# Mamba convolution reads its input from PSUM, with the bias added there by TensorE

**Trace summary.** The page is one execution under the profiler, slowest core; times in us unless marked ns, Lnnn a source line. Parts: engine busy times, 40 slices in busy tenths (PEclk is TensorE's granted clock), DMA queues, the critical chain, the costliest instruction groups (busy, mean ns, idle before and its releaser), DMA issues.

```text
span 2633.4 us, 37625 instructions
## 1 busy us (share of the span) xinstructions
PE 2283.4 (87%) x14094; PEld 1290.3 (49%) x14138; DVE 1785.7 (68%) x2366; ACT 1730.1 (66%) x3437; POOL 1032.5 (39%) x577
## 2 busy tenths in 40 slices
PE   4887999989888798988988889898898878989889
PEld 2554545552455454655245545455425554545542
DVE  4577979654468697976346779796535677879743
ACT  2556959467455695946845579694584547778657
POOL 0001838533200293853410039394250004848515
PEclk9999999899999899999999989998999998989899
DMA  7000101003100010100400001010040001001013
GB/s 210 9 1 17 49 17 41 17 9 109 42 9 1 17 49 17 48 9 9 124 26 9 1 25 41 25 41 9 13 128 10 1 1 33 32 25 40 9 37 105
DMA packets 46226, 93.21 MB, mean 35 GB/s; under 512 B 9808, under 2 KB 27856, under 8 KB 46032
## 3 DMA queue, kind: packets, MB, share of 16 engines
q1 hardware_dynamic: 43856, 88.56, 11.1%
q10 hardware_dynamic: 2176, 2.10, 0.2%
HBM read 87.22 MB, written 3.41 MB: 34 GB/s over the span
## 4 chain that ended last, share of the span: by engine, by line
PE 55%; DVE 14%; issue 14%; ACT 9%; POOL 7%; DMA 0%; SPq 0%; POOLq 0%; DVEq 0%; ACTq 0%
PE ps L1544 17%; PE ps L1538 8%; POOL region L518 5%; PE ps L1357 4%; PE ps L1374 4%; PE ps L1270 4%; PE ps L1389 3%; PE ps L1257 2%; ACT region L607 2%; PE ps L1298 2%; DVE region L920 2%; DVE region L936 2%; PE ps L1576 1%; PE ps L1491 1%; DVE stats L868 1%
## 5 line engine op out<-in xcount | busy, mean ns | idle before, releaser
L1538 PEld LDWEIGHTS ps<-ident,region 128*128 128x128 f32 x1920 | 248.4, 146 | 278.5 <-issue 228.7
L709 ACT ACTIVATE region<-region,small 128x510 f32<-128x510 f32 x512 | 367.8, 718 | 16.0 <-DVE xT L1146 9.2
L462 POOL TENSOR_TENSOR rstd<-var_eps,minus_half 128x2 f32<-128x2 f32 x56 | 41.9, 748 | 801.0 <-DVE var_eps L879 699.8
L717 ACT ACTIVATE region<-region 128x512 f32<-128x512 f32 x480 | 338.1, 707 | 0.3
L1146 DVE TENSOR_TENSOR_SCAN region<-region,ps 128x512 f32<-128x512 f32 x256 | 312.3, 1220 | 21.1 <-ACT region L709 3.0
L1538 PE MATMUL ps<-ident,region 128*128 128x128 f32 x1920 | 297.3, 281 | 31.8 <-ACT region L717 31.8
L504 POOL TENSOR_TENSOR region<-region 128x1024 f32<-128x1024 f32 x128 | 302.9, 2367 | 47.0 <-DVE region L1146 46.7
L607 ACT ACTIVATE region<-ps,region 128x256 f32<-128x256 f32 (+1 forms) x512 | 221.8, 445 | 139.2 <-DVE region L920 122.2
L1374 PE MATMUL ps<-ident,region 128*128 128x128 f32 x1408 | 206.2, 292 | 72.3 <-ACT region L591 26.2
L1544 PE MATMUL ps<-region,ident 128*128 128x512 f32 x512 | 263.9, 603 | 0.0
L518 POOL TENSOR_TENSOR region<-region 128x512 f32<-128x512 f32 x120 | 152.0, 1275 | 240.3 <-DVE region L1200 240.3
(11 more groups left out here) (238 smaller groups left out, 4300.3 us busy)
## 6 DMA issues: line engine op xcount, KB each, us to landing
region<-c_dram SPq DMA_DIRECT2D x64, 512.0 KB, 3.7
region<-gates_dram SPq DMA_DIRECT2D x256, 128.0 KB, 2.8
ctx_in<-in_ctx SPq DMA_DIRECT2D x8, 256.0 KB, 3.3
x_in<-in_x SPq DMA_DIRECT2D x8, 256.0 KB, 3.0
w_in<-in_inT SPq DMA_DIRECT2D x2, 1024.0 KB, 10.1
mask_in<-in_mask SPq DMA_DIRECT2D x8, 256.0 KB, 3.0
side<-in_side SPq DMA_DIRECT2D x8, 256.0 KB, 2.9
out<-x ACTq DMA_DIRECT2D x8, 256.0 KB, 2.3
```

The source lines that it names most:

```text
L709: actv.activation(dA[:, p % 2, :].rearrange("p (g t) -> p g t", g=PAIR)[:, :, 1:], delta[:, m, :].rearrange("p (g t) -> p g t", g=PAIR)[:, ...
L717: actv.activation(buT[n % 2][:, tt, :], duT[:, tt, :], ACT.Copy, scale=bT[:, tt, n:n + 1])\
L1538: ins = pe.transpose(ps[:, BU_BANK + q % 4, of(0, tt)], buT[n % 2][:, tt, m * P:(m + 1) * P], ident[:])
```

**Timings so far.**

- time, median of 3 runs: 2636.32 us
- time of the profiled execution: 2635.27 us
- its span in the profile: 2633.4 us
- TensorE busy, share of the span: 87%
- VectorE / ScalarE / GpSimd busy: 68% / 66% / 39%
- mean granted TensorE clock: 0.951
- chain that ended last: TensorE: 55%
- chain: VectorE / issue / ScalarE / GpSimd: 14% / 14% / 9% / 7%

**Task.**

```python
def mamba_block(x, Wi, bi, cw, cb, Wx, Wdt, bdt, A_log, D, Wo, bo, dt_rank, n):
    xr = x @ Wi.T + bi                       # 256 -> 2 * 512 features
    xs, res = jnp.split(xr, 2, axis=-1)
    xs = depthwise_conv1d(jnp.swapaxes(xs, 1, 2), cw, cb)      # 5 taps along the tokens
    xs = jax.nn.silu(jnp.swapaxes(xs, 1, 2))
    x_dbl = xs @ Wx.T
    dlt, B, C = jnp.split(x_dbl, [dt_rank, dt_rank + n], axis=-1)
    delta = jax.nn.softplus(dlt @ Wdt.T + bdt)
    y = selective_scan(xs, delta, -jnp.exp(A_log), B, C, D)
    y = y * jax.nn.silu(res)
    return y @ Wo.T + bo
```

**Change tried.** The in-projection's bias of the convolution half is added in PSUM by a bf16 product of three rows, so four more bias rows are loaded and split at set-up. ScalarE's copy of the convolution tiles to SBUF is gone; its taps and VectorE's read PSUM. The gate tiles go to banks 4 to 7. The x-projection (bank 4) waits for the first gate tile's activation, and the filler products behind it for all four.

```diff
-BIAS_ROWS = ["L0_xattn_bv", "L0_xattn_bo", "L1_xattn_bv", "L1_xattn_bo", "out_b0", "out_b1", "L1_ffn_bo"]
+BIAS_ROWS = ["L0_xattn_bv", "L0_xattn_bo", "L1_xattn_bv", "L1_xattn_bo", "out_b0", "out_b1", "L1_ffn_bo",
+             "in_b00", "in_b01", "in_b10", "in_b11"]
+BIAS_IN = 7
...
-        bias_parts = sb("bias_parts", [P, 2, D], BF16)
+        bias_parts = sb("bias_parts", [P, 3, D], BF16)
...
-            for i in range(8):
+            for i in range(12):
                 r = 32 * (i % 4)
-                load(bias_rows[r:r + 32, i // 4, :], a[BIAS_ROWS[min(i, 6)]].partition_broadcast(32), "bias_loaded")
+                load(bias_rows[r:r + 32, i // 4, :], a[BIAS_ROWS[min(i, 10)]].partition_broadcast(32), "bias_loaded")
...
                     for m in range(DT):
                         actv.wait_ge(sem["in_ps"], 2 * DT * l + m + 1)
-                        actv.activation(xp[:, m, :], ps[:, m, :], ACT.Identity, bias=b_in[l][:, m:m + 1])\
-                            .then_inc(sem["in_sb"], 1)
-
-                        actv.wait_ge(sem["in_sb"], DT * l + m + 1)
-                        actv.activation(xs[:, m, :], xp[:, m, :], ACT.Identity, scale=conv5_w[l][:, m, 2:3],
+                        actv.activation(xs[:, m, :], ps[:, m, :], ACT.Identity, scale=conv5_w[l][:, m, 2:3],
                                         bias=conv5_b[l][:, m:m + 1]).then_inc(sem["conv5_mid"], 1)
                         if m >= 1:
-                            actv.activation(last_tap[m - 1], xp[:, m, :], ACT.Copy, scale=conv5_w[l][:, m, 4:5])\
+                            actv.activation(last_tap[m - 1], ps[:, m, :], ACT.Copy, scale=conv5_w[l][:, m, 4:5])\
                                 .then_inc(sem["last_tap_ready"], 1)
                     for m in range(DT):
                         actv.wait_ge(sem["in_ps"], 2 * DT * l + DT + m + 1)
-                        actv.activation(gate_res[:, m, :], ps[:, m, :], ACT.Silu,
+                        actv.activation(gate_res[:, m, :], ps[:, 4 + m, :], ACT.Silu,
...
-                        o, u = rows(xs[:, m, :]), rows(xp[:, m, :])
+                        o, u = rows(xs[:, m, :]), rows(ps[:, m, :])
...
                     def project_in(m):
+                        if m < DT:
+                            i = BIAS_IN + 2 * l + m // 2
+                            b0, cut = 32 * (i % 4), slice((m % 2) * P, (m % 2 + 1) * P)
+                            pe.matmul(ps[:, m, :].rearrange("p (a b) -> p a b", b=P), bias_parts[b0:b0 + 3, i // 4, cut],
+                                      ones_bf[b0:b0 + 3, :].unsqueeze(1).to_broadcast([3, 4, P]), start=True, stop=False)
                         for k in range(KD):
-                            ins = pe.matmul(ps[:, m % 4, :], w_in[l][:, k, m * P:(m + 1) * P], xT[:, k, :],
-                                            start=(k == 0), stop=(k == KD - 1))
+                            ins = pe.matmul(ps[:, m, :], w_in[l][:, k, m * P:(m + 1) * P], xT[:, k, :],
+                                            start=(k == 0 and m >= DT), stop=(k == KD - 1))
                         ins.then_inc(sem["in_ps"], 1)
 
                     for m in range(DT):
                         project_in(m)
                     for m in range(DT):
-                        pe.wait_ge(sem["in_sb"], DT * l + m + 1)
                         project_in(DT + m)
+                    pe.wait_ge(sem["gate_ready"], DT * l + 1)
                     for m in range(DT):
                         pe.wait_ge(sem["xs_ready"], DT * l + m + 1)
                         ins = pe.matmul(ps[0:DTR + 2 * NS, 4, :], w_x[l][:, m, :], xs[:, m, :],
                                         start=(m == 0), stop=(m == DT - 1))
                     ins.then_inc(sem["xdbl_ps"], 1)
+                    pe.wait_ge(sem["gate_ready"], DT * (l + 1))
                     keep_busy(4, 5)
```

More of the change, by code:

```diff
@@ L81 @@
     scale2_ready rounded_ready q8hT_ps q8hT_sb down_ps down_added   (convolution MLP)
-    in_ps in_sb gate_ready conv5_mid last_tap_ready last_tap_added conv5_done xs_ready xdbl_ps
+    in_ps gate_ready conv5_mid last_tap_ready last_tap_added conv5_done xs_ready xdbl_ps
     low_rank_sb dt_ps tanh_ready relu_ready bT_ps bT_sb b_first_ps abs_ready ln_ready delta_ready du_first du_rest duT_ps duT_sb
@@ L243, in program @@
         window_f = part([S])
-        bias_rows = part([2, D])
-        bias_high = part([2, D], BF16)
+        bias_rows = part([3, D])
+        bias_high = part([3, D], BF16)
         taken[0] = 0
@@ L801, in _ @@
                                              AX.X, ALU.add))
-            dve.wait_ge(sem["bias_loaded"], 16 * 8)
+            dve.wait_ge(sem["bias_loaded"], 16 * 12)
             flat_b, flat_p, flat_h = (t.rearrange("p a b -> p (a b)") for t in (bias_rows, bias_parts[:], bias_high))
@@ L1675, in layouts @@
         a[f"out_b{l}"] = arr(m + "out_proj_b")[l].reshape(1, D)
+        for i in range(2):
+            a[f"in_b{l}{i}"] = arr(m + "in_proj_b")[l][i * D:(i + 1) * D].reshape(1, D)
         small[f"conv5_w{l}"] = by_partition(arr(m + "conv_w")[l].reshape(DI, TAPS))
```

**Forecast.** TensorE was taken to set the pace around the change: 2636.3 + 3.3 (eight blocks at +0.41 us) + 3.0 (set-up) = 2642.6 us; as some may be hidden, the forecast was 2642.2 us, range 2638.0 to 2647.0.

**Outcome.** New time over old: 1.0065, so slower.

The changed kernel takes 2650.39 us (median of 7 runs, 2646.45 to 2655.82). The kernel before, in 7 runs beside it, takes 2635.33 us (2627.46 to 2639.29). The ratio is 1.0065, 95% interval 1.0051 to 1.0079: slower, and by more than twice what was forecast. The profiled executions differ by 15.2 us (spans 2633.4 and 2648.6 us), so the two traces can account for it.

The account below looks back on a forecast made before the run.

Parts of the forecast that it names:

- TensorE, not the convolution, would set the pace of the block: Mamba block: TensorE sets the pace around the change; the convolution costs only about 0.37 us, in the x-projection.
- new waits: Mamba block: the added waits on the gate halves should be met in time; no cost was counted for them.
- the earlier end of the convolution: Mamba block, x-projection: four activations fewer and PSUM reads end the convolution earlier, winning at most 0.37 us per block.
- about 0.22 us each when pipelined: In-projection: four added bf16 products cost 0.88 us, less 0.1 us for a lighter first weight load: 0.78 us per block.
- four more bias transfers and VectorE's longer splitting: Set-up: transfers add 1.9 us, VectorE's seven steps about 1.7 us; with 0.56 us to spare, +3.0 us before the first normalisation.

**Why the forecast had the direction right and the size wrong.**

The kernel became slower by 15.1 us (ratio 1.0065, interval 1.0051 to 1.0079), and the forecast was about 6 us, range up to 2647.0 us.

**The main cause.** Four bf16 products of 3 rows now stand among the 128-row f32 passes of each Mamba block's in-projection, one ahead of each tile. Each but the first, which has no passes ahead of it, holds TensorE for 0.51 us, though a product of the same columns with 128 rows adds only 0.21 us: the small product's weight load waits until the passes before it have all but run out, and the next f32 load comes 0.32 us behind it. These two waits are the hand-over. The in-projection grows from 13.84 to 15.70 us, on the path that sets the end. With the products left out it took 13.84 us again and the kernel's ratio to before was 1.0009 (0.9997 to 1.0022). With 128 rows instead of 3, and the same types, each product cost 0.21 us at full clock (1.93 us a tile instead of 2.23), with 32 rows still 0.51, and four 3-row products put together ahead of all passes cost 0.54 us for the four (there they ran two at a time, so this is not the hand-over alone). The Trainium skill, "TensorEngine Tiling (Array Packing)", section "Key Properties", says that changing the tiling mode drains TensorE. The traces agree: 0.76 us without a weight load ahead of each 3-row or 32-row product that stands behind f32 passes, 0.24 us ahead of a 128-row one. That the small products run in another tiling mode than the passes is inferred from their rows; no view names the mode.

**Step by step.**

- That TensorE, not the convolution, would set the pace of the block: right. The x-projection no longer waited at all, neither for the convolution nor for the gate half, whose new waits were expected to be met in time.
- That the earlier end of the convolution would give at most 0.37 us a block: right. It gave 0.36 us (3.63 instead of 3.99 us from the x-projection to the low-rank activation), and without the bias products the whole block took 17.47 us instead of 17.83.
- That four bias products cost "about 0.22 us each when pipelined", 0.78 us a block: this is the step that failed. They cost 1.86 us. The 0.22 us came from four equal 128-row products that stand together in the trace of before. It told nothing of a product with other rows between 128-row passes. The block lost 1.50 us instead of 0.41, in eight blocks 12.0 us instead of 3.3. The right price was to be read before the change: this kernel already adds other biases with 3-row products, and one of them shows the same 0.76 us without a load and the same distance of about 0.32 us to the next load (16 of its 56 such products have the 0.76 us). Timeline of TensorE's weight loads before:

```profile
107.07 0.19 PEld L1306 LDWEIGHTS ps<-ctxT,w_k 128*128 128x128 f32 x1 [0.24 <-issue]
108.02 0.09 PEld L1262 LDWEIGHTS ps<-bias_parts,ones_bf 3*128 3x128 bf16 x1 [0.76 <-issue]
108.33 0.73 PEld L1321 LDWEIGHTS ps<-w_v,ctxT 128*128 128x128 f32 x4 [0.23 <-issue]
```

- That four more bias transfers and VectorE's longer splitting would make the set-up 3.0 us longer: too high, 1.78 us. The last bias transfer was issued 1.8 us later, but VectorE could start only 0.9 us later (13.30 instead of 12.39), and its seven steps took 1.4 us longer, not 1.7; 0.5 of these 2.3 us went into the wait that VectorE had behind them before. In the profiled execution without the bias products the same set-up cost 1.46 us.
- The clock was left out. In the profiled executions three of eight in-projections had the lower granted clock near their start instead of two. Each such block cost 1.65 us more than one at full clock, before 1.48, because before the slower in-projection hid 0.22 us of the wait for the convolution (3.77 instead of 3.99 us). Together that is 2.0 us.

**What stays open.** Where the lower clock falls was not settled. In the two profiled executions the mean granted clock is 0.951 before and 0.950 after, hardly different. But with 128-row products all eight in-projections had the lower clock near their start, and with the products all put first six did, and both kernels stayed at ratios of 1.0051 (1.0034 to 1.0067) and 1.0050 (1.0033 to 1.0066), though at full clock either saves about 1.1 us a block or more. Ahead of the in-projection TensorE waits 0.84 to 0.85 us for VectorE's copy of the turned input, in all these kernels.

The clock is not an accident of the profiled executions alone: the mean granted clock was 0.951 to 0.956 in 14 executions of the kernel before, 0.948 to 0.952 in seven of the changed one, and 0.945 to 0.949 in five of the kernel with the products first. It goes with the time inside one kernel too: the kernel before took 2635.04 to 2637.00 us at 0.951 and 2627.79 and 2628.37 us at 0.956. The changed kernel took 2647.56 us in its one execution at 0.951, so at that clock it is slower by 10.6 to 12.5 us. At one and the same mean clock of 0.949 the changed kernel took 2651.87 us, with 128-row products 2645.59 and 2646.29, and with the products first 2642.07 and 2642.26. These few executions suggest that both variants save some 6 and 10 us where the clock is alike, but why the clock differs between the kernels is not known. So the hand-over is shown by durations at full clock and by leaving the products out; how much of it a wider product or another order gives back in the whole kernel's time is not shown.

**What to carry to other kernels.**

A small product put between large ones is not priced by its columns alone. Look in the trace for one with the same number of rows between the same neighbours, and if it has fewer rows, count the passes' end before it and the unhidden weight load behind it (here 0.51 us instead of 0.21). To put such products together, or to give them all 128 rows, made them cheaper at full clock (0.54 us for four that ran in pairs, and 0.21 us each); compare the whole kernel's time and granted clock before counting on it. Taking a copy off ScalarE was worth only what TensorE had waited behind it, here 0.36 us a block, and the work moved to TensorE, which sets the pace, cost in full.

**What the runs showed of the hardware beyond this.**

VectorE and GpSimd had been slowing one another in the convolution. The two lines are the convolution's VectorE steps in the first block, before and after, from the groups by line (busy us, mean ns):

```profile
L1093 DVE SCALAR_TENSOR_TENSOR region<-region,small 128x510 f32<-128x510 f32 (+1 forms) x13 | 11.1, 866 | 3.6 <-ACT region L671 2.3 <-POOL region L489 1.0
```

```profile
L1091 DVE SCALAR_TENSOR_TENSOR region<-ps,small,region 128x510 f32<-128x510 f32 (+1 forms) x13 | 9.6, 748 | 3.2 <-ACT region L669 1.9 <-POOL region L491 0.9
```

And GpSimd's additions of the last tap over the same stretch, before and after:

```profile
L489 POOL TENSOR_TENSOR region<-region 128x508 f32<-128x508 f32 x3 | 4.4, 1479 | 8.3 <-ACT region L674 8.3
```

```profile
L491 POOL TENSOR_TENSOR region<-region 128x508 f32<-128x508 f32 x3 | 3.3, 1085 | 9.5 <-ACT region L672 9.5
```

With both inputs in SBUF eleven of the thirteen steps took 741 to 752 ns and two, which ran beside GpSimd's additions, 1456 and 1569; with one in PSUM none took over 751, and GpSimd's additions fell from 1479 to 1085 ns. Over all eight blocks the longest step took 1674 ns before and 751 after. The Trainium skill, "SBUF — State Buffer", section "Who interferes with whom", says that a VectorE instruction with two SBUF inputs contends with a GpSimd instruction that reads SBUF, and that one with a single SBUF input, outside VectorE's modes that use both ports, does not; both traces agree. What share this has in the 0.36 us by which the x-projection ends sooner, beside the removed copies of ScalarE, was not tried; more it could not give, since TensorE then waits for nothing there.

Put ahead of all passes, four 3-row products in a row took 0.61 us to the end of the last one. Four 128-row ones of the same 512 columns took 1.04 us in the trace of before (at 249.97). The first two 3-row products read one group of 32 partitions and the last two another, and the four starts stand in two pairs, in all eight blocks with no more than 0.01 us between the two of a pair. The 128-row ones start 0.22 us apart each. So products of few rows ran two at a time; that the two of a pair are those of different groups is inferred from the code, and four in one group were not tried.
